# Two waits in another order, in a recurrent scan on eight cores

### Which function is being tuned?

```python
def _derivative(q, p, drive, coupling, bias):
    i_couple = jnp.tanh(q) @ coupling.T
    dq = q - q ** 3 / 3.0 - p + drive + i_couple + bias
    dp = EPSILON * (q + ALPHA - BETA * p)
    return (dq, dp)

def _rk4_step(q, p, drive, coupling, bias):
    dq1, dp1 = _derivative(q, p, drive, coupling, bias)
    dq2, dp2 = _derivative(q + 0.5 * DT * dq1, p + 0.5 * DT * dp1, drive, coupling, bias)
    dq3, dp3 = _derivative(q + 0.5 * DT * dq2, p + 0.5 * DT * dp2, drive, coupling, bias)
    dq4, dp4 = _derivative(q + DT * dq3, p + DT * dp3, drive, coupling, bias)
    ...
```

### What was edited?

TensorE's two waits ahead of the coupling products change places: the one on tanh now stands before the one on the spread-out q. In VectorE's `state`, the first stage of a step (i = 0) had the wait on the polynomial's sum before the wait on the field; now it has them in the order that stages 1 to 3 have already. No instruction that computes is added, removed or moved.

```diff
@@ osc of TensorE
+                pe.wait_ge(tanh_ready, 4 * t + i + 1)
                 if t or i:
                     pe.wait_ge(q_ready, 4 * t + i)
-                pe.wait_ge(tanh_ready, 4 * t + i + 1)
                 for n in range(2):
                     for m in range(2):
                         coupled(c_mid, th_hi, n, m)
@@ state of VectorE
-                if i == 0:
-                    dve.wait_ge(sum_ready, 4 * t + i + 1)
                 dve.wait_ge(field_ready, 4 * t + i + 1)
-                if i > 0:
-                    dve.wait_ge(sum_ready, 4 * t + i + 1)
+                dve.wait_ge(sum_ready, 4 * t + i + 1)
                 total = h_record(t, i + 1)[:, :, AT_Q]
```

### What does the profiler show before the change?

How to read it: one execution, slowest core, us unless ns; L and a number is a source line. 1 busy time by engine, 2 the same in 40 slices (tenths; PEclk the granted TensorE clock), 3 DMA queues, 4 the chain that set the end, 5 groups by cost and what they waited for, 6 DMA issues and landing times.

```text
span 732.6 us, 41807 instructions; the slowest of 8 cores (724.3 to 732.6 us)
## 1 busy us (share of the span) xinstructions
PE 608.3 (83%) x16006; PEld 531.5 (73%) x16006; DVE 534.8 (73%) x3864; ACT 211.5 (29%) x1122; POOL 354.4 (48%) x1372
## 2 busy tenths in 40 slices
PE   7899654788989889888888899998998878989773
PEld 3346433688888888777777888888998877878662
DVE  4574748788788878876777777777777878787645
ACT  2355331123524224322222233222222222322301
POOL 4589774544454444544444444444444445452310
PEclk7555655555555555555555555555555555555557
DMA  6930000000000000000000000000000000000000
GB/s 157 319 103 2 1 1 1 4 4 4 4 5 4 4 5 4 5 4 4 4 4 4 5 4 4 4 5 4 4 4 4 5 4 4 5 4 8 5 1 8
DMA packets 4730, 13.47 MB, mean 18 GB/s; under 512 B 946, under 2 KB 2290, under 8 KB 4404
## 3 DMA queue, kind: packets, MB, share of 16 engines
q1 hardware_dynamic: 4384, 10.60, 4.9%
q10 hardware_dynamic: 148, 0.20, 0.1%
HBM read 10.54 MB, written 0.26 MB: 15 GB/s over the span
## 4 chain that ended last, share of the span: by engine, by line
PE 58%; DVE 11%; issue 9%; ACT 6%; POOL 1%; DVEq 0%; POOLq 0%
PE s_ps L1508 27%; PE s_ps L1529 10%; DVE s_ps L1733 5%; PE s_ps L1599 4%; ACT r_th L1406 4%; PE s_ps L1638 4%; PE s_ps L1616 2%; PE s_ps L2173 2%; PE s_ps L1498 1%; PE s_ps L2211 1%; PE s_ps L2126 1%; DVE r_last_q L1735 1%; PE s_ps L1628 1%; ACT c_n L1471 1%; DVE c_rn L1776 1%
## 5 line engine op out<-in xcount | busy, mean ns | idle before, releaser
L1508 PE MATMUL s_ps<-r_th,w_c_mid 128*128 128x2 bf16 x2048 | 169.4, 165 | 65.4 <-ACT r_th L1406 61.8
L1508 PEld LDWEIGHTS s_ps<-r_th,w_c_mid 128*128 128x128 bf16 x2048 | 139.6, 105 | 89.9 <-DVE r_later L1738 63.8
L1406 ACT ACTIVATE r_th<-s_ps 128x4 f32<-128x4 f32 x511 | 87.4, 171 | 312.4 <-DVE s_ps L1733 311.3
L1508 PE MATMUL s_ps<-r_th,w_c_hi 128*128 128x2 bf16 x2048 | 169.0, 166 | 0.3 <-issue 0.2
L1529 PE MATMUL s_ps<-hidden,w_hh_hi 128*128 128x2 bf16 x1536 | 145.9, 165 | 4.1 <-DVE hidden L1764 3.4
L1529 PE MATMUL s_ps<-hidden,w_hh_mid 128*128 128x2 bf16 x1536 | 145.8, 165 | 1.3 <-issue 1.3
L1508 PEld LDWEIGHTS s_ps<-r_th,w_c_hi 128*128 128x128 bf16 x2048 | 137.3, 105 | 1.5 <-issue 0.8
L1529 PE MATMUL s_ps<-c_h_mid,w_hh_hi 128*128 128x2 bf16 x1536 | 134.9, 165 | 0.9 <-issue 0.9
L1349 POOL TENSOR_TENSOR r_scaled<-r_coef,r_later 128x8 f32<-128x8 f32 x384 | 79.2, 206 | 109.6 <-DVE r_later L1721 108.1
L1508 PE MATMUL s_ps<-r_th_mid,w_c_hi 128*128 128x2 bf16 x2048 | 126.7, 166 | 0.5 <-issue 0.2
L1529 PEld LDWEIGHTS s_ps<-hidden,w_hh_hi 128*128 128x128 bf16 x1536 | 122.1, 104 | 5.9 <-DVE hidden L1764 3.7
(11 more groups left out here) (356 smaller groups left out, 1685.9 us busy)
## 6 DMA issues: line engine op xcount, KB each, us to landing
l_w<-in_w_gate_up SPq DMA_DIRECT2D x1, 1408.0 KB, 18.9
g_w_f<-in_gate_w SPq DMA_DIRECT2D x1, 768.0 KB, 8.0
g_w_f<-in_up_w SPq DMA_DIRECT2D x1, 768.0 KB, 9.9
g_w_f<-in_down_w SPq DMA_DIRECT2D x1, 768.0 KB, 11.9
g_ih<-in_w_ih SPq DMA_DIRECT2D x1, 768.0 KB, 13.9
c_w<-in_w_hh SPq DMA_DIRECT2D x1, 768.0 KB, 16.3
l_qkv<-in_w_qkv SPq DMA_DIRECT2D x1, 768.0 KB, 20.8
l_w<-in_w_down SPq DMA_DIRECT2D x1, 704.0 KB, 20.6
```

The costliest lines, as they stand in the source:

```text
L1406: nc.scalar.activation(th[:], q, ACT.Tanh).then_inc(tanh_ready, 1)
L1508: return nc.tensor.matmul(out[:, n * B:(n + 1) * B], w[:, m, n * P:(n + 1) * P], x[:, m], start=False, stop=True, skip_group_check=True)
```

### How long did it take before?

| | before |
|---|---|
| time, median of 3 runs (lowest to highest) | 734.72 us (732.12 to 735.81) |
| the profiled execution's own time; its span | 734.47 us; 732.6 us |
| busy: PE, DVE, POOL, ACT | 608.3 (83%), 534.8 (73%), 354.4 (48%), 211.5 (29%) us |
| chain that ended last, by engine | PE 58%, DVE 11%, issue 9%, ACT 6%, POOL 1% |
| L1508, products with c_mid: x2048, mean; idle before | 165 ns; 65.4 us, of it 61.8 after tanh (L1406) |
| L1733, the state's first write: x384, mean; idle before | 170 ns; 67.4 us, of it 63.5 after the products (L1508) |
| L1349 POOL, L1355 POOL, L1721 DVE scan: mean | 206, 228, 219 ns |

### Faster or slower?

Run time went down by 3.3%.

The changed kernel takes 710.47 us (median of 4 runs, 709.77 to 710.66) against 734.83 us before (732.12 to 735.81): a ratio of 0.9673, with a 95% interval of 0.9646 to 0.9699. It is faster by 24.4 us.

A forecast was written before the change was run, and what follows sets the result against it. A loop of short dependent instructions and handoffs, about 1 us a stage, was taken as the bound. TensorE's 36 us plus VectorE's 9 us made 45 at most; about half, some 21 us, gave 714 us, 8 in 10 within 700 to 729.

The forecast's parts named there:

- short handoffs of one loop: Tanh, products, the state's write and tanh again, with the handoffs between engines, bind the kernel at about 1 us a stage.
- The size of one handoff: Some 0.07 us lost where the open wait is second: TensorE's handoff in 512 stages, VectorE's in 128.
- about half of the 45 us: Of at most 45 us (TensorE 36, VectorE 9), some 21 us were expected to reach the kernel's end.
- Where the rest goes: The gain not reaching the end was put down to TensorE's queue in some stages and to the polynomial's loop.
- stages bound by TensorE's queue: Some stages wait for TensorE's queue of other products and gain nothing; 61.8 us idle before L1508 shows how much waits.
- the polynomial's loop over GpSimd and VectorE taking over as the bound: Its 206 + 228 + 219 ns of work and three handoffs per stage, close to 1 us, are not shortened.
- The way to the other side: With tanh first, TensorE's weight load and product start some 0.05 us later in 512 stages: about 750 us; chance of slower 0.05.

### Why was the prediction right in the outcome, and where a step was off?

The main cause: most of the 24.4 us come from the order of TensorE's two waits (with them alone turned round the kernel took 717.9 us beside 736.0, 18.0 us less), the rest from VectorE's two waits in stage 0 (with these alone 729.3 us, 6.6 us less). Of two waits ahead of one instruction, the one written second becomes an instruction of its own ahead of the one that carries the other. Where that lone wait is the open one, the handoff costs 60 to 70 ns more: tanh to weight load 114 ns before and 52 after, stage 0's products to state 107 and 37. That it is the open wait standing alone, and not the number of waits, was shown on ScalarE: with a second wait added, the handoff to the tanh was 94 ns with the open one apart and 34 with the met one apart, and the kernel took 723.2 and 711.6 us.

- That short handoffs of one loop set the scan's time was right: 182 ns less per step, x 128 steps = 23.3 us, with busy times that hardly moved.
- The size of one handoff, 0.07 us on both engines, read from places of the kernel before that had the two orders already, was right: 62 ns on TensorE and 70 ns on VectorE. The reason was left open in the prediction ("a cost where the wait still open is the second of two"); the built program has it.
- That about half of the 45 us would arrive was right in size: 24 us. By the measured handoffs the bound is 512 x 62 + 128 x 70 ns = 41 us.
- Where the rest goes was half right, and this is the step that was off. It was put down to stages bound by TensorE's queue, and to the polynomial's loop over GpSimd and VectorE taking over as the bound in each stage. Of what their handoffs lost, stages 0 and 3 gave 127 of 132 ns and 60 of 62, so neither the queue nor the loop took much there. The loop took over in stage 2 alone: the state starts over 60 ns after its products in 77 of 100 steps, 36 before (129 ns in the median, 38 before). Stages 1 and 2 together took 1033.7 + 1107.6 = 2141 ns before and 1024.7 + 1120.7 = 2145 ns with the change. When GpSimd's and VectorE's waits in that loop were turned round as well, stage 2 fell from 1121 to 1052 ns and the kernel to 700.6 us, 0.956 of its time before.
- Stage 1, which gave 9 ns, was held by something that the prediction does not name: VectorE's rest of the tanh. The four products that need it now start 58 ns after it is done, 117 before, and with the loop's waits turned round stage 1 still took 1018 ns. No run moved the rest itself, so this part is read from the traces alone.
- The way to the other side, that the weight load profits from having the earlier wait out of its way, did not happen: the weight load comes 62 ns sooner. Before the change it carried that earlier wait itself and stood behind the lone wait on the tanh, so it could not start early in any case.

The traces hold the lone waits as records of their own, and these show where the 60 to 70 ns go. A lone open wait starts 32 to 42 ns after the producer's end in the median, which is about when an instruction that carries its wait starts (34 to 52 ns). It then takes 17 ns on ScalarE, 21 on VectorE and 51 on TensorE, and the instruction behind it starts another 45, 45 and 25 ns later (94, 107 and 114 ns in all). That an instruction which carries its wait can stand ready behind it, and one behind a lone wait is taken up only when that has passed, is a reading of these figures; no run tests it by itself. The Trainium skill, Perfetto Trace Analysis, "Per-engine timelines", draws the first half of it so: an instruction of VectorE, ScalarE or TensorE is decoded and pushed into a wait queue, and the sequencer goes on. The 34 ns with a riding wait and the 94 ns behind a lone one on ScalarE agree with it.

### What carries over to other kernels?

Where two waits stand in front of one instruction in a loop that is bound by handoffs, look in the built program for the one that stands alone, and see to it that this is the one met first; here that meant to write the wait on the later producer first. Then cut the loop into stretches, from state to state, and look in each at what the instruction really waits for: here two of four stretches took no gain, stage 2 because another loop over two engines held it, with the same fault in its own waits, and stage 1 because its products then waited for another operation of VectorE. A median gap that grows after a change (38 to 129 ns between stage 2's products and state) marks a stretch that is held elsewhere, and one that shrinks to the shortest handoff (117 to 58 ns behind the tanh's rest) names the new holder.

### What did the runs show of the hardware?

The same order cost nearly the same on all engines where it was tried: TensorE 62 ns, VectorE 70, ScalarE 60, GpSimd 65 (143 to 78). Of the cost, 17 to 51 ns are the lone wait itself on ScalarE, VectorE and TensorE, the rest mostly the time from its end to the instruction. A lone wait that is already met cost nothing that shows: 0.9671 of the time before with it, 0.9673 without. TensorE did not keep all that its first product won: on the slowest core the first product starts 56 ns after the tanh in the median where it started after 144, but the second follows it by 48 ns where it followed by 25, so that from the second product on 64 of the 88 ns are left.
